# New order of the first loads, transposes by DMA in place of TensorE, and the output product two steps behind, in an eight-core layer of gated slot attention and feed-forward

## The diff under test

The first loads come in the order x, Wk, the second 512 tokens' x, Wq, Wf, Wv, Wo. The first products are all keys of both 512-token groups, then the queries of the first, then the gate and the values; units 0 to 3 have two fills each instead of four. Wo is loaded and cast by the DMA into its place, and the norm's weight is multiplied into the heads' output instead. Keys and heads' output are transposed by DMAs from SBUF to SBUF, issued by SyncE; the keys' buffer is laid out by unit for that, and `ktm` and `ofm` have two buffers. Wo's product stands two steps behind its unit; the last two stand among the feed-forward's first products, after `f` 19 and 27. The second half of Wv's product and one fill trade places. Five constants come in one load. The last tile of the output is done in two halves.

```diff
-    ktm = at("ktm", 148, [128, D], BF16)
+    ktm = [at("ktm%d" % i, kb, [128, 8, 128], BF16) for i, kb in enumerate((148, 199))]
-    ofm = at("ofm", 162, [128, 8, 128], BF16)
+    ofm = [at("ofm%d" % i, kb, [128, 8, 128], BF16) for i, kb in enumerate((162, 201))]
...
+    def fills(u):
+        if u < 4:
+            return [qk_item(1, 8 + 2 * u), None, qk_item(1, 9 + 2 * u), None]
+        if u < NU - 4:
+            return [qk_item(u // 4 + 1, 4 * (u % 4) + i) for i in range(4)]
+        return [("w1", 0, 4 * (u - NU + 4) + i) for i in range(4)]
+    def mids(u):
+        if u + 1 < NU:
+            return [("z", u + 1), ("v", u + 1, 0), ("v", u + 1, 1)]
+        return [("w1", 0, 16), ("w1", 0, 17), None]
+    START = [qk_item(0, i) for i in range(8)] + [qk_item(1, i) for i in range(8)] + \
+            [qk_item(0, i) for i in range(8, 16)]
+    plan += START + [("z", 0), ("v", 0, 0), ("v", 0, 1)]
     for u in range(NU):
-        plan += step_items(u)
+        f, m = fills(u), mids(u)
+        plan += [it for it in (f[0], m[0], m[1], f[1], f[2], f[3], m[2]) if it is not None]
...
         def _(e):   # sync
-            e.wait_ge(S["d_wv1"], 16)
-            for i in range(8):
-                e.dma_start(out=wstg[:, i, :] if i < 7 else wstg7[:], in_=wo_h.ap()[i]).then_inc(S["d_wo"], 16)
...
+            def key_transpose(u):
+                e.wait_ge(S["ac_fill"], idx[("k", u // 4, 7)] + 1)
+                if u >= 2:
+                    e.wait_ge(S["pe_D"], updates_before(u - 1))
+                e.dma_start(out=ktm[u % 2][:], in_=kf[u // 4 % 2][:, u % 4].rearrange("p f t -> p (f t)"),
+                            transpose=True).then_inc(S["d_kT%d" % (u % 2)], 16)
+            def out_transpose(u):
+                e.wait_ge(S["dv_on"], 4 * u + 4)
+                if u >= 2:
+                    e.wait_ge(S["pe_A"], u - 1)
+                e.dma_start(out=ofm[u % 2][:], in_=otm[:].rearrange("p r h f -> p (r h f)"), transpose=True
+                            ).then_inc(S["d_oT%d" % (u % 2)], 16)
+            key_transpose(0)
             decay(0)
             for u in range(NU):
+                if u + 1 < NU and has_update(u + 1):
+                    key_transpose(u + 1)
+                if u >= 1:
+                    load_residual(u - 1)
+                    out_transpose(u - 1)
                 if u + 1 < NU and has_update(u + 1):
                     decay(u + 1)
-                if u >= 1:
-                    e.wait_ge(S["po_x1f"], u)
-                    e.dma_start(out=x1f_h.ap()[(u - 1) * 128:u * 128, :], in_=x1f[:]).then_inc(S["d_sxf"], 16)
+                if u >= 2:
+                    store_x1(u - 2)
...
             load_x(0)
-            e.dma_start(out=wf[:], in_=wf_h.ap()).then_inc(S["d_wf"], 16)
             for nm, dst, src in (("wk", wk, wk_h), ("wq", wq, wq_h)):
                 for i in range(4):
                     e.dma_start(out=dst[:, 2 * i:2 * i + 2], in_=src.ap()[:, 2 * i:2 * i + 2]
                                 ).then_inc(S["d_%s%d" % (nm, i)], 16)
+                if nm == "wk":
+                    load_x(1)
+            e.dma_start(out=wf[:], in_=wf_h.ap()).then_inc(S["d_wf"], 16)
             for i in range(2):
                 e.dma_start(out=wv[:, i], in_=wv_h.ap()[:, i]).then_inc(S["d_wv%d" % i], 16)
-            load_x(1)
+            e.dma_start(out=wo[:], in_=wo_h.ap()).then_inc(S["d_wo"], 16)
...
         def _(e):   # tensor
-            e.wait_ge(S["d_c"], 16 * 5)
+            for it in START:
+                product(it)
             product(("z", 0))
-            for i in range(16):
-                product(qk_item(0, i))
-                if i == 1:
-                    gates(0)
             product(("v", 0, 0))
+            e.wait_ge(S["d_c"], 16)
+            gates(0)
             product(("v", 0, 1))
...
-                if has_update(u):
-                    if u >= 2:
-                        e.wait_ge(S["dv_res"], 2 * (u - 1))
-                    for i in range(8):
-                        k = tr(psb[4][:, i * 128:(i + 1) * 128], k_[:, i, t0:t0 + 128], i == 0, i == 7)
-                    k.then_inc(S["pe_kT"], 1)
-                product(fills[0])
+                product(f[0])
...
                 if has_update(u):
-                    e.wait_ge(S["dv_kt"], updates_before(u) + 1)
+                    e.wait_ge(S["d_kT%d" % (u % 2)], 16 * eb_uses[u])
+                    if u >= 3:
+                        e.wait_ge(S["dv_res"], 2 * (u - 2))
...
-                if u >= 1:
-                    out_transpose(u - 1)
-                for it in mids:
-                    product(it)
+                product(m[0])
+                product(m[1])
+                if f[1] is not None:
+                    product(f[1])
...
-                    out_product(u - 1)
+                    out_product(u - 2)
...
-            for f in range(16, 19):
+            for f in range(18, 20):
                 product(("w1", 0, f))
-            out_transpose(NU - 1)
-            for f in range(19, 21):
+            e.wait_ge(S["dv_res"], 2 * (NU - 2))
+            out_product(NU - 2)
+            for f in range(20, 28):
                 product(("w1", 0, f))
+            e.wait_ge(S["dv_res"], 2 * (NU - 1))
             out_product(NU - 1)
-            for f in range(21, 32):
+            for f in range(28, 32):
                 product(("w1", 0, f))
...
         def _(v):   # vector
-            v.wait_ge(S["d_wo"], 16 * 8)
-            for i in range(8):
-                v.tensor_scalar(wo[:, i, :], wstg[:, i, :] if i < 7 else wstg7[:], gcol[:, i % 2:i % 2 + 1], 0.0,
-                                ALU.mult, ALU.add).then_inc(S["dv_wo"], 1)
...
-                for hh in range(2):
-                    v.tensor_tensor(otm[:, :, hh, :], ps[6 + hh][:].rearrange("p (r f) -> p r f", r=2),
-                                    col4(20).rearrange("p (r a) -> p a r", a=2)[:, hh, :].rearrange(
-                                        "p (r b) -> p r b", b=1).broadcast_to([128, 2, 256]), ALU.mult
-                                    ).then_inc(S["dv_on"], 1)
+                for h in (0, 2, 1, 3):
+                    v.scalar_tensor_tensor(otm[:, h // 2, h % 2, :], ps[6 + h % 2][:, (h // 2) * 256:(h // 2) * 256 + 256],
+                                           sml[:, 20 + h:21 + h], grow[:], ALU.mult, ALU.mult
+                                           ).then_inc(S["dv_on"], 1)
-            def evict_oT(u):
-                v.wait_ge(S["pe_oT"], u + 1)
-                v.tensor_copy(ofm[:].rearrange("p a t -> p (a t)"), psb[2][:]).then_inc(S["dv_oTe"], 1)
...
-                if upd:
-                    v.wait_ge(S["pe_kT"], nup + 1)
-                    v.tensor_copy(ktm[:], psb[4][:]).then_inc(S["dv_kt"], 1)
```

More of the change, by code:

```diff
@@ L79, in build_program @@
     qf = [at("qf%d" % i, 84 + 16 * i, [128, 8, 512], BF16) for i in range(2)]
-    kf = [at("kf%d" % i, 92 + 16 * i, [128, 8, 512], BF16) for i in range(2)]
-    wstg = at("wstg", 116, [128, 7, D], F32)
+    kf = [at("kf%d" % i, 92 + 16 * i, [128, 4, 8, 128], BF16) for i in range(2)]
     x1t = at("x1t", 132, [128, 8, 512], BF16)
@@ L111, in build_program @@
     junkx = at("junkx", 193, [128, D], BF16)
[L112 to L118, removed]
+    cst = at("cst_s", 195, [128, 264], F32)
+    tri, cb = cst[:, 0:128], cst[:, 256:260]
+    fcol = cst[:, 128:256].rearrange("p (a f) -> p a f", a=4)
+    idb = at("idb_s", 196.125, [128, 128], BF16)
+    frow = at("fwork", 196.375, [128, 6, 32], F32)
+    sml = at("small", 197.25, [128, 64], F32)
     ebc = [at("ebc%d" % i, 197.5 + 0.125 * i, [128, 2], F32) for i in range(2)]
+    grow = at("grow", 198, [128, VD], F32)
     w1 = [at("w1_%d" % i, kb, [128, 8, 8, 128], BF16) for i, kb in enumerate((16, 0, 84, 32))]
@@ L144, in qk_item @@
         return ("k", c, i) if i < 8 else ("q", c, i - 8)
[L146 to L152, removed]
+    def fills(u):
[11 more added lines that the diff above has]
+    plan += START + [("z", 0), ("v", 0, 0), ("v", 0, 1)]
     for u in range(NU):
-        plan += step_items(u)
+        f, m = fills(u), mids(u)
+        plan += [it for it in (f[0], m[0], m[1], f[1], f[2], f[3], m[2]) if it is not None]
     for c in range(NC):
-        plan += [("w1", c, f) for f in range(16 if c == 0 else 0, 32)]
+        plan += [("w1", c, f) for f in range(18 if c == 0 else 0, 32)]
     idx = {it: n for n, it in enumerate(plan)}
@@ L161, in build_program @@
             for n in range(len(plan))]
-    w1_before = [sum(1 for it in plan[:n] if it[0] == "w1") for n in range(len(plan))]
     w2_piece = {u: None for u in range(NU)}
@@ L200, in _ @@
         def _(e):
-            for dst, src in ((tri[:], tri_h), (idb[:], idb_h), (fcol[:], fcol_h), (gcol[:], gcol_h),
-                             (cb[:], cb_h)):
-                e.dma_start(out=dst, in_=src.ap()).then_inc(S["d_c"], 16)
-            e.wait_ge(S["d_wv1"], 16)
-            for i in range(8):
```

(183 more changed lines are left out.)

79 lines of the change are left out of this document (39 added, 40 removed).

## What the kernel has to compute

```python
# x [16, 2048, 1024]; 4 heads, K = V = 256, 64 slots; DFF 4096
q = silu((x @ Wq).reshape(b, t, H, K)); k = silu((x @ Wk).reshape(b, t, H, K))
v = (x @ Wv).reshape(b, t, H, V)
f = log_sigmoid((x @ Wf).reshape(b, t, H, M)) / 8.0
s = 1.0 - exp(f)
# recurrence over tokens, per head
hk = hk * exp(f_t) + outer(k_t, s_t); p = softmax((q_t * K ** -0.5) @ hk)
hv = hv * exp(f_t) + outer(s_t, v_t); o_t = p @ hv
o = o * rsqrt(mean(o * o, -1) + EPS) * g_norm_w
x = layernorm(x + o.reshape(b, t, H * V) @ Wo)
hidden = x @ W1 + b1
act = relu(hidden + 0.1 * (cos(th) * wr + sin(th) * wi) * wi * sin(th + 0.1 * hidden))
y = layernorm(x + act @ W2 + b2)
```

## Where the time went without the edit

| | before |
|---|---|
| time, median (lowest) of 3 runs | 1577.82 us (1577.79) |
| profiled execution, time / span of the slowest core | 1576.86 / 1575.3 us |
| TensorE busy | 1501.2 us (95%) |
| VectorE, ScalarE, GpSimd busy | 45%, 36%, 32% |
| TensorE busy in the first 80 us, by 20 us | 0.00, 14.82, 20.00, 2.97 us |
| TensorE busy, 100 to 200 and 200 to 300 us | 99.06, 99.00 us |
| TensorE busy, 640 to 680 and 680 to 720 us | 36.10, 32.96 us |
| DMA engines' busy share and rate, 20 to 40 us | 1.05, 173 GB/s |
| the same, 200 to 300 us | 0.62, 127 GB/s |
| last of Wv landed; last of Wo landed | 54.7 us; 73.8 us |
| last TensorE matmul ended; last VectorE one began | 1564.9 us; 1569.3 us |

### Its profile

How to read it: one execution, slowest core, us unless ns; L and a number is a source line. 1 busy time by engine, 2 the same in 40 slices (tenths; PEclk the granted TensorE clock), 3 DMA queues, 4 the chain that set the end, 5 groups by cost and what they waited for, 6 DMA issues and landing times.

```text
span 1575.3 us, 25612 instructions; the slowest of 8 cores (1571.3 to 1575.3 us)
## 1 busy us (share of the span) xinstructions
PE 1501.2 (95%) x8448; PEld 727.3 (46%) x8448; DVE 702.3 (45%) x1320; ACT 566.6 (36%) x1093; POOL 508.1 (32%) x805
## 2 busy tenths in 40 slices
PE   3599999999999999889999999999999999999997
PEld 1255555555555555434444444444444444444443
DVE  0154544443444445654364273463462553643632
ACT  2255555555555555442032131141230320320410
POOL 2036665665666666542200200201101102002002
PEclk9899999999999999999999999999999999999999
DMA  9804366645554556749202103104003021031001
GB/s 148 207 22 101 88 129 112 133 106 126 108 118 102 115 113 136 147 102 292 82 1 81 54 1 94 41 1 108 27 11 110 15 67 67 1 81 68 26 27 54
DMA packets 76941, 134.78 MB, mean 86 GB/s; under 512 B 45550, under 2 KB 49676, under 8 KB 74508
## 3 DMA queue, kind: packets, MB, share of 16 engines
q1 hardware_dynamic: 66588, 92.78, 20.7%
q0 software_dynamic: 10224, 40.37, 14.6%
HBM read 114.75 MB, written 50.36 MB: 105 GB/s over the span
## 4 chain that ended last, share of the span: by engine, by line
PE 90%; DMA 5%; DVE 2%; issue 1%; POOL 1%; ACT 1%; SPq 0%; POOLq 0%; DVEq 0%; ACTq 0%
PE ps L603 28%; PE ps L449 26%; PE ps L424 12%; PE ps L469 7%; PE ps L440 7%; DMA wv_s<-wv 3%; PE ps L409 2%; PE ps L432 2%; DMA eblr<-ebl_scr 1%; PE ps L572 1%; PE ps L494 1%; PE ps L454 1%; DMA wstg<-wo 1%; PE ps L528 1%; PE ps L564 1%
## 5 line engine op out<-in xcount | busy, mean ns | idle before, releaser
L449 PE MATMUL ps<-x1t,w 128*128 128x512 bf16 x2048 | 447.0, 379 | 3.0 <-DVE uu L648 2.8
L449 PEld LDWEIGHTS ps<-x1t,w 128*128 128x128 bf16 x2048 | 199.0, 98 | 244.9 <-issue 8.3
L810 ACT ACTIVATE sn<-ps,fwork 128x512 bf16<-128x512 f32 x256 | 175.5, 686 | 262.6 <-PE ps L449 243.0
L648 DVE SCALAR_TENSOR_TENSOR uu<-sn,fwork,ps 128x512 bf16<-128x512 bf16 x256 | 190.9, 746 | 126.9 <-ACT sn L810 126.9
L603 PE MATMUL ps<-w,acl 128*128 128x512 bf16 x1024 | 226.2, 379 | 0.0
L603 PE MATMUL ps<-w,ach 128*128 128x512 bf16 x1024 | 226.2, 379 | 0.0
L389 POOL TENSOR_TENSOR small<-small 128x1 f32<-128x1 f32 x32 | 6.2, 193 | 666.2 <-DVE yp L758 666.2
L889 ACT ACTIVATE junky<-yp 128x1024 bf16<-128x1024 f32 x32 | 33.8, 1056 | 422.2 <-DVE yp L758 409.2
L758 DVE SCALAR_TENSOR_TENSOR yp<-ps,xr 128x512 f32<-128x512 f32 x64 | 41.7, 689 | 260.9 <-PE ps L603 260.9
L603 PEld LDWEIGHTS ps<-w,ach 128*128 128x128 bf16 x1024 | 100.3, 98 | 120.7
L603 PEld LDWEIGHTS ps<-w,acl 128*128 128x128 bf16 x1024 | 100.1, 98 | 120.9
(11 more groups left out here) (115 smaller groups left out, 1547.2 us busy)
## 6 DMA issues: line engine op xcount, KB each, us to landing
xres<-x SPq DMA_DIRECT2D x32, 512.0 KB, 5.7
x1f_scr<-x1f SPq DMA_DIRECT2D x32, 512.0 KB, 3.0
xr<-x1f_scr SPq DMA_DIRECT2D x32, 512.0 KB, 3.2
y<-yp SPq DMA_DIRECT2D x32, 512.0 KB, 2.6
xc<-xt POOLq DMA_DIRECT2D x8, 1024.0 KB, 12.4
x1b_scr<-x1f POOLq DMA_DIRECT2D x32, 256.0 KB, 7.3
w2b_scr<-w POOLq DMA_DIRECT2D x16, 512.0 KB, 9.3
w<-w POOLq DMA_DIRECT2D x4, 2048.0 KB, 18.6
```

The lines of the kernel that those rows point to most:

```text
L449: k = mm(out[:], w1[f // 8][:, f % 8, dc, :], x1t[:, dc, :], start=dc == 0, stop=dc == 7)
L648: v.scalar_tensor_tensor(uu[m % 2][:], sn[m % 2][:], CC[:, f:f + 1], ps[bank[n]][:], ALU.mult, ALU.add).then_inc(S["dv_u"], 1)
L810: act(sn[m % 2][:], src[:], AF.Sin, scale=0.1, bias=BS[:, f:f + 1]).then_inc(S["ac_fill"], 1)
```

## Forecast, written ahead of the run

TensorE was taken to bound the kernel, busy 99 of 100 us in the attention's steady stretch. From 1577.8 us, minus 27 (start), 43 (transposes) and 1.5 (end), plus 12 given back, came 1518 us, range 1502 to 1546.

## Timing with the edit

The kernel now needs 4.5% more time.

| | before | after |
|---|---|---|
| time, median (lowest) | 1577.80 us (1577.01) | 1656.63 us (1641.17) |
| ratio, with its 95% interval | | 1.0447 [1.0372, 1.0521] |
| profiled execution, time / span of the slowest core | 1576.86 / 1575.3 us | 1686.5 / 1684.9 us |
| spans of the eight cores | 1571.3 to 1575.3 us | 1581.0 to 1684.9 us |

What follows compares the result with a forecast made beforehand.

Steps and rivals of the forecast that it cites:

- The transposing DMAs fit: In the attention's units: each 256 KB DMA transpose takes about 3.5 us, within most of a 17 us step.
- the decay rows: In the queue SyncE feeds: slow transposes could hold up these rows behind them, every step waiting 2 or 3 us.
- The way to the other side: Small-packet transposes out of SBUF run several times slower, all 32 steps wait: about 1600 us; slower by over 2%, chance 0.07.
- The start: First loads and products: waits of 22.3 and 16.2 us go, some 14 of 38.5 us stay, about 27 us gained.
- the two fills fewer in units 0 to 3: Units 0 to 3: with only two fills each the softmax chain shows, 5 us given back.
- The transposes leave TensorE: In the units: transposes of keys (18.3 us) and heads' output (19.8), plus a 5.3 us wait, go: 43 us gained.
- The end: Last output tile: doing it in halves saves about 1.5 us.
- the crowding at the last product with Wo and W2: Last Wo product close to W2, first output tile hanging on the last stored unit: 5 us given back.

## Review

### Why the prediction was wrong

The forecast was 1518 us, in a range of 1502 to 1546; measured were 1656.6. **The main cause of the slowdown is that the transposing DMAs and the large loads of x and W1 hold each other up when they run at the same time.** Three numbers show it: with both transposes back on TensorE, and all else of the change kept, the kernel took 1564.2 us; with plain copies of the same bytes in the same places it took 1567.4; and with all the transposes kept but the later loads of x and W1 cut to an eighth it took 1559.6. It takes both parties: take away either and about 90 us return. Some of what the small loads gave back is not the collision, as the loads cost a little without the transposes too: with these on TensorE the steps to units 5 and 31 grew by 6.5 and 4.5 us. In which part of the DMA path they meet (the engines' turns, the issue, the memory) no run separates.

Step by step:

- *The transposing DMAs fit: 256 KB lands in about 3.5 us, and each has most of a 17 us step. This is the step that failed.* I scaled it from the 1 MB transpose of `x1t` (the feed-forward's input) out of device memory, which lands in 7.4 us in the median of eight. Landing from issue, of the keys' transposes on the slowest core (min/median/max), and of the output's:

```profile
DMA to landing us min/median/max: 4.3/10.2/48.9
```

```profile
DMA to landing us min/median/max: 3.0/10.5/55.1
```

  The best cases were near the forecast, the medians three times it, the worst fourteen to sixteen times. The error was to judge room by the mean DMA share (0.62) and a median, where TensorE waits for the worst transfer in a stretch, and this one ran beside 2 MB of W1. The trace of the kernel before had a warning that I did not read. Seven of its eight transposes of `x1t` run from 741.7 us on, in the feed-forward, where the DMA engines are mostly 0 to 0.4 busy. The one in the attention, at 254.6 us, took 16.1 us to land and held SyncE 12.6 us in its issue:

```profile
L241 SPq DMA_TRANSPOSE x1t<-x1b_scr x1: 12622/12622/12622, 254.6 to 254.6; - x1
...
DMA to landing us min/median/max: 6.3/7.4/16.1
```

  The Trainium skill (DMA: Bandwidth & Descriptors, "Queues, rings and completion order") says that each DMA engine takes turns between queues packet by packet. Many small packets on one queue beside large ones on another would then suffer most; the 1050 added small packets for each transpose and the recovery with plain copies agree with it, but no trace here shows the turns themselves.

- *Where the delay enters.* I had named the decay rows (the factors that a unit's states are scaled by), which stand behind the transposes in SyncE's queue. They do wait, but the larger delays are nearer: TensorE waited 67.3 us on the keys themselves, and VectorE 144.8 us for its single output buffer, with the unit's softmax behind it. On the chain of work that ended last the output's transposes have 9% of the span, the loads of x 4%, the keys' 3%. With the output alone by DMA the kernel took 1608.3 us, with the keys alone 1614.9: each path is enough. The loads suffer as well: TensorE waited 40.5 us for x in the changed kernel, and 1.0 before, and the first 2 MB of W1 took 52.8 us to land, and 19.0 before.

- *The way to the other side was named, with about 1600 us, but drawn wrong, and slower by over 2% was given only 0.07.* It had small, slow packets out of SBUF and a queue held up, as measured, but every step waiting 2 or 3 us. Instead most steps were undisturbed, and nine of 31 took 23 to 63 us on the slowest core: those beside a load of x (1 MB written) or W1 (2 MB), and one behind the 1 MB transpose. Of the ten steps beside a 512 KB piece of W2 alone, nine took 18.3 us; and the steps that also had a load of x beside them took 17.9 to 18.2 once x and W1 were cut to an eighth.

- *The start, 27 us gained less 5 us for the two fills fewer in units 0 to 3: about right by itself, not beside the transposes.* The wait for the last constant (22.3 us) and the one for the first mask (16.2 us) went, and 17.1 us on Wk stayed, for which I had 14; the softmax that shows between the fewer fills cost 6.5 us in three waits. With the transposes on TensorE unit 4 started 25.8 us earlier than before, for a forecast of 22. In the changed kernel it was 16.6 us, since the first step, beside the first loads, took 20.9 us in place of 11.4. What I missed besides is that the step to unit 5 grew, by 6.5 us with the transposes on TensorE, because the third group of x is issued late for the shorter steps.

- *The transposes leave TensorE, 43 us: too large.* I took the busy time of the rows, 38.1 us, and a wait of 5.3. Their rows overlap with their neighbours (eight transposes have a span of 0.61 us, and the next product starts 0.45 us after their start), so 16 of them stand for about 0.9 us of a step. An undisturbed step takes 19.1 us with them on TensorE and all else of the change kept, and 18.3 with them on DMA: 0.8 us a step, or some 25 us over 31 steps, not 43. Against before (18.9) it is 0.6 us, as the rest of the change lengthened the step by 0.2; on core 2 the key products waited 1.9 us in three steps for ScalarE, and before for nothing.

- *The end, 1.5 us by halves: half of it.* From the last matmul to the end of the span it was 10.4 us before and 9.7 with the halves. For the crowding at the last product with Wo and W2 I gave 5 us back; from unit 31 to the end of the span it was 893.7 us before and 895.8 after, so some 3 of them came.

Without the collision the time would have been some 1544 us by my estimate: 1518, and 18 for the transposes, 6.5 for the step to unit 5 and 1 for the end. That is no run: with plain copies, which leave TensorE as free as the transposing ones, it was 1567.4, as the steps beside the loads of x and W1 stayed longer (25.1, 27.1 and 29.1 us to units 5, 28 and 30).

What stays open, besides the place where the two kinds of transfer meet: the cores with odd numbers were delayed more in the changed kernel (1623.5 to 1684.9 us against 1581.0 to 1600.5), and as clearly with the keys alone by DMA, but not with the output alone; no run was made for that. Nor was a second `otm` buffer tried, or the loads of x and W1 in pieces of 512 KB.

### What to carry to other kernels

A transpose moved from TensorE to DMA needs room in the worst stretch, not on average: list what large transfers run beside each one, and ask how long the consumer can go without it. Value the work that leaves TensorE by the distance between starts, not by busy time. When several things change at once, put one back at a time: here the rest of the change together was worth 14 us, and the transposes hid it under 92. Where a price is read off a median, look at the one row that ran under the conditions you are moving to.

### What was not expected of the hardware

- Issuing a transposing DMA can hold the issuing engine, as one of the kernel before had (12.6 us): in the changed kernel SyncE spent 1.2 us on it when the queue was empty, a median of 6.3 us on the output's, which follow the keys' and the residual rows, and 48.2 us beside W1. Plain copies of the same tiles took 0.47 to 1.3 us to issue.

```profile
L256 SPq DMA_TRANSPOSE ofm<-otm x32: 1222/6286/48196, 91.3 to 817.7; - x32
```

- A transpose of 256 KB out of SBUF took 3.0 us at best, 87 GB/s by my division. The Trainium skill (DMA: Bandwidth & Descriptors, "Latency and other measured facts") has 261 GB/s for a transposing DMA, measured on one kernel. From issue to landing nothing here reached it: the fastest 1 MB one from memory took 5.9 us (in the kernel with plain copies for the others), 178 GB/s.
- The DMA engines' share can be above 1 while little is moved: 1.30 with 76 GB/s beside W1, against 0.61 with 97 GB/s in an undisturbed stretch. The share alone doesn't tell how much room there is.
